# A window-attention block: another order of norms and products in the first chunks, and other last stores

### What is the reference?

```python
def _L0_conv_ref(x, Wqkv, bqkv, Wm, bm, rel_table):   # x (32, 16, 16, 96), already normalised
    B, G, P, D = x.shape                              # P = 16 tokens in a window
    H, DH = 3, 32
    qkv = x @ Wqkv + bqkv
    q, k, v = jnp.split(qkv, 3, axis=-1)
    q = q.reshape(B, G, P, H, DH) * SCALE
    k = k.reshape(B, G, P, H, DH)
    v = v.reshape(B, G, P, H, DH)
    attn = jnp.einsum('bgihd,bgjhd->bghij', q, k)
    bias = rel_table[REL_IDX].reshape(P, P, H).transpose(2, 0, 1)
    attn = jax.nn.softmax(attn + bias[None, None], axis=-1)
    out = jnp.einsum('bghij,bgjhd->bgihd', attn, v)
    out = out.reshape(B, G, P, D)
    return out @ Wm + bm

def _gn(v, G=32, eps=1e-05):
    B_, H_, W_, C_ = v.shape
    g = v.reshape(B_, H_, W_, G, C_ // G)
    m = jnp.mean(g, axis=(1, 2, 4), keepdims=True)
    s = jnp.var(g, axis=(1, 2, 4), keepdims=True)
    return ((g - m) / jnp.sqrt(s + eps)).reshape(v.shape)

x = x + _L0_conv_ref(_gn(x), Wqkv, bqkv, Wm, bm, rel_table)
```

### Which lines change?

In the first five chunks the order of steps on ScalarE, VectorE and TensorE is another. In the loop, VectorE reads the group sums (`group_means`) ahead of the reciprocals. The sum of the last chunk has a tile of its own, `y_last`, and is one operation for each half, from one PSUM bank. The store of the chunk before it is issued by ScalarE.

```diff
@@ -110,6 +110,7 @@
         o_t = sb("o_t", [P, 2, TOK])
         y_out = sb("y_out", [P, 2, NB * C])
         y_sum = sb("y_sum", [P, 2, NB * C])
+        y_last = sb("y_last", [P, NB * C])
 
 
         ps_x = [ps(f"ps_x{i}", [P, NB, P]) for i in range(2)]
@@ -127,7 +128,6 @@
         x_banks = [bank.rearrange("p b t -> p (b t)") for bank in ps_x]
         s_ps = [bank[:, 0:NB * H * PAIR].rearrange("p (g k) -> p g k", k=PAIR) for bank in (ps_s, x_banks[0])]
         y_ps = [bank[:, 0:NB * C] for bank in (ps_y, x_banks[1])]
-        y_half = (y_ps[1], ps_s)
 
         weights_loaded = sem("weights_loaded")
         out_weights_loaded = sem("out_weights_loaded")
@@ -194,12 +194,6 @@
                 return [(0, 0, NB // 2), (1, NB // 2, NB)]
             return [(0, 0, NB)]
 
-        def columns(half):
-
-            if half == 0:
-                return [(0, NB * C)]
-            return [(0, NB * C // 2), (NB * C // 2, NB * C)]
-
         def uses(c, slots):
 
             return 16 * (c // slots + 1)
@@ -235,8 +229,8 @@
 
             def store_half(half):
                 rows = slice(half * P // 2, (half + 1) * P // 2)
-                sp.wait_ge(y_ready, LAST - len(ON_POOL) + 1 + 2 * half)
-                sp.dma_start(out_dram[LAST][rows, :], y_out[rows, LAST % 2, :]).then_inc(y_stored[LAST % 2], 16)
+                sp.wait_ge(y_ready, LAST - len(ON_POOL) + 1 + half)
+                sp.dma_start(out_dram[LAST][rows, :], y_last[rows, :]).then_inc(y_stored[LAST % 2], 16)
 
             def load_pair_rel():
 
@@ -292,7 +286,6 @@
                     spread_v(c)
                 if 0 <= c - 2:
                     store(c - 2)
-            store(LAST - 1)
             store_half(0)
             store_half(1)
             sp.wait_ge(y_stored[0], 16 * (CHUNKS // 2))
@@ -506,16 +499,16 @@
             copy_k0_q(0)
             copy_k2(0)
 
+            copy_k1(1)
             normalised_x(2)
-            copy_k1(1)
             copy_v(1)
+            copy_k2(1)
             exponentials(0)
             copy_k0_q(1)
-            copy_k2(1)
-
+
+            normalised_x(3)
+            copy_k2(2)
             copy_k1(2)
-            copy_k2(2)
-            normalised_x(3)
             copy_k0_q(2)
             exponentials(1)
             copy_v(2)
@@ -540,6 +533,8 @@
             exponentials(LAST)
             for c in ON_POOL:
                 copy_y(c)
+            act.wait_ge(y_pool, len(ON_POOL))
+            nc.scalar.dma_start(out_dram[LAST - 1], y_out[:, (LAST - 1) % 2, :]).then_inc(y_stored[(LAST - 1) % 2], 16)
 
         @block.vector
         def _(dve):
@@ -686,12 +681,9 @@
             def residual_half(half):
                 rows = slice(half * P // 2, (half + 1) * P // 2)
 
-                if half == 0:
-                    dve.wait_ge(y_stored[LAST % 2], uses(LAST - 2, 2))
-                for group, (c0, c1) in enumerate(columns(half)):
-                    dve.wait_ge(y_done, LAST + 1 + half + group)
-                    nc.vector.tensor_tensor(y_out[rows, LAST % 2, c0:c1], y_half[group][rows, c0:c1],
-                                            x_in[rows, LAST % X_SLOTS, c0:c1], ALU.add).then_inc(y_ready, 1)
+                dve.wait_ge(y_done, LAST + 1 + half)
+                nc.vector.tensor_tensor(y_last[rows, :], y_ps[1][rows, :], x_in[rows, LAST % X_SLOTS, :],
+                                        ALU.add).then_inc(y_ready, 1)
 
             make_constants()
             channel_stats(0)
@@ -710,16 +702,16 @@
 
             row_maxima(0)
             less_max(0)
+            group_means(3)
             transpose_exp(0)
             k_last_head(2)
-            group_means(3)
+            channel_stats(4)
             reciprocals(0)
             normalise(0)
             transpose_o(0)
             row_maxima(1)
             less_max(1)
 
-            channel_stats(4)
             residual(0)
             transpose_exp(1)
             row_maxima(2)
@@ -737,9 +729,9 @@
                 residual(c - 4)
                 row_maxima(c - 2)
                 less_max(c - 2)
-                reciprocals(c - 3)
                 if c < CHUNKS:
                     group_means(c)
+                reciprocals(c - 3)
                 normalise(c - 3)
                 transpose_exp(c - 2)
                 if c < CHUNKS:
@@ -886,11 +878,10 @@
                 pe.wait_ge(o_ready, LAST + 1 + half)
                 rows = slice(half * P // 2, (half + 1) * P // 2)
                 o = o_t[:, LAST % 2, :].rearrange("c (b p) -> c b p", b=NB)
-                for group, (c0, c1) in enumerate(columns(half)):
-                    for b in range(c0 // C, c1 // C):
-                        last = nc.tensor.matmul(y_half[group][rows, b * C:(b + 1) * C], o[:, b, rows], w_m_sb[:, :],
-                                                start=True, stop=True, tile_position=(0, half * P // 2))
-                    last.then_inc(y_done, 1)
+                for b in range(NB):
+                    last = nc.tensor.matmul(y_ps[1][rows, b * C:(b + 1) * C], o[:, b, rows], w_m_sb[:, :],
+                                            start=True, stop=True, tile_position=(0, half * P // 2))
+                last.then_inc(y_done, 1)
 
             pe.wait_ge(warm_ready, 1)
             keep_warm(4)
@@ -911,26 +902,26 @@
             v_product(0)
             q_product(0)
 
+            group_stats_product(2)
             k_second_head(1)
-            group_stats_product(2)
             transpose_x(3)
             v_product(1)
             scores(0)
+            group_stats_product(3)
             q_product(1)
 
+            v_product(2)
             transpose_x(4)
-            v_product(2)
-            group_stats_product(3)
             k_second_head(2)
             exp_v(0)
+            q_product(2)
             scores(1)
-            q_product(2)
 
             pe.wait_ge(out_weights_loaded, 16 * 2)
             pe.wait_ge(ones_ready, 1)
             output_product(0)
+            scores(2)
             k_second_head(3)
-            scores(2)
             group_stats_product(4)
             exp_v(1)
             q_product(3)
```

### Where does the old version spend its time?

How to read it: one execution, slowest core, us unless ns; L and a number is a source line. 1 busy time by engine, 2 the same in 40 slices (tenths; PEclk the granted TensorE clock), 3 DMA queues, 4 the chain that set the end, 5 groups by cost and what they waited for, 6 DMA issues and landing times.

```text
span 106.0 us, 3829 instructions
## 1 busy us (share of the span) xinstructions
PE 94.5 (89%) x1410; PEld 76.6 (72%) x1410; DVE 83.4 (79%) x246; ACT 76.5 (72%) x155; POOL 40.8 (38%) x124
## 2 busy tenths in 40 slices
PE   5869997899999999999999999999999999997840
PEld 5756474658888888787888888878787886766730
DVE  6674473599989898989898989889898986778950
ACT  6946849983959687877869595959595959998210
POOL 6933261431506152524233342525161607323330
PEclk9999999999999999999999999999999999999999
DMA  2443652221513434251526151433131323300024
GB/s 73 121 112 125 137 162 75 76 78 33 148 57 78 153 80 152 62 163 45 160 71 176 52 182 33 139 110 114 35 119 25 88 68 93 114 0 6 23 92 114
DMA packets 8647, 9.92 MB, mean 94 GB/s; under 512 B 2643, under 2 KB 8628, under 8 KB 8628
## 3 DMA queue, kind: packets, MB, share of 16 engines
q1 hardware_dynamic: 8628, 9.68, 31.5%
HBM read 3.30 MB, written 3.15 MB: 61 GB/s over the span
## 4 chain that ended last, share of the span: by engine, by line
PE 66%; DVE 12%; issue 7%; ACT 4%; DMA 4%; POOL 2%; DVEq 0%; POOLq 0%; ACTq 0%
PE ps_q L819 12%; PE ps_v L829 11%; PE ps_y L881 11%; PE ps_s L850 10%; PE ps_ok L869 9%; PE ps_x L778 6%; PE ps_ok L800 3%; DMA x_in<-in_x_dram 2%; PE ps_y L789 2%; DVE chan_parts L593 2%; DVE shifted L623 2%; DVE row_max L614 2%; DMA out_dram<-y_out 2%; DVE o_t L657 1%; DVE o_n L650 1%
## 5 line engine op out<-in xcount | busy, mean ns | idle before, releaser
L829 PEld LDWEIGHTS ps_v<-w_qkv_sb,xn_t 128*128 128x128 f32 x128 | 16.6, 191 | 6.9 <-issue 6.2
L495 ACT ACTIVATE expd<-shifted 128x384 f32<-128x384 f32 (+1 forms) x17 | 8.4, 502 | 14.9 <-DVE shifted L623 14.9
L428 ACT ACTIVATE xn_t<-ps_x,shift,rstd 96x256 f32<-96x256 f32 x32 | 16.2, 556 | 3.9 <-POOL shift L353 3.5
L869 PE MATMUL ps_ok<-v_bd,exp_t 128*32 128x132 f32 x384 | 17.6, 276 | 0.9 <-DVE exp_t L634 0.9
L819 PE MATMUL ps_q<-xn_t,w_qkv_sb 128*128 128x512 f32 x32 | 17.9, 641 | 0.0
L334 POOL TENSOR_TENSOR mean_sq<-group_stats 96x2 f32<-96x2 f32 x14 | 2.7, 192 | 38.1 <-DVE group_stats L607 38.1
L829 PE MATMUL ps_v<-w_qkv_sb,xn_t 128*128 128x128 f32 x128 | 17.0, 276 | 0.4 <-ACT v_sb L471 0.4
L881 PE MATMUL ps_y<-w_m_sb,o_t 128*128 128x96 f32 x120 | 16.3, 279 | 0.2 <-DVE o_t L657 0.2
L850 PE MATMUL ps_s<-k_bd,q_t 128*32 128x96 f32 x496 | 13.8, 248 | 2.9 <-POOL k_bd L368 2.1
L881 PEld LDWEIGHTS ps_y<-w_m_sb,o_t 128*128 128x128 f32 x120 | 14.5, 191 | 1.8 <-issue 0.9
L800 PE MATMUL ps_ok<-xn_t,w_qkv_sb 128*32 128x512 f32 x30 | 15.7, 605 | 0.0
(11 more groups left out here) (66 smaller groups left out, 137.7 us busy)
## 6 DMA issues: line engine op xcount, KB each, us to landing
x_in<-in_x_dram SPq DMA_DIRECT2D x16, 192.0 KB, 2.5
out_dram<-y_out SPq DMA_DIRECT2D x15, 192.0 KB, 2.1
v_bd<-v_sb SPq DMA_DIRECT2D x56, 49.5 KB, 2.0
k_bd<-k_bd SPq DMA_DIRECT2D x1, 192.0 KB, 3.2
out_dram<-y_out SPq DMA_DIRECT2D x2, 96.0 KB, 2.4
k_bd<-k_bd SPq DMA_DIRECT2D x1, 180.0 KB, 3.6
pair_rel<-in_L_conv_rel_table_dram SPq DMA_DIRECT2D x8, 1.2 KB
w_qkv_sb<-in_L_conv_Wqkv_dram SPq DMA_DIRECT2D x1, 108.0 KB
```

Source lines behind the costliest of these rows:

```text
L428: last = nc.scalar.activation(dst, src, ACT.Identity, bias=shift[:, par, i:i + 1], scale=rstd[:, par, i:i + 1])
L829: last = nc.tensor.matmul(ps_v[:, b, :], xn_t[:, par, b * P:(b + 1) * P], w_qkv_sb[:, 2 * C - D:3 * C], start=True, stop=True)
L869: last = nc.tensor.matmul(ps_o[h * D:(h + 1) * D, b, :, :], exp_t[:, par, b, h, :], v_bd[:, par, :, b, h, :], start=True, stop=True, tile_ ...
```

### How long did it take before?

| what | value |
|---|---|
| time, median of 3 runs | 107.76 us (107.61 to 107.81) |
| profiled execution, its time | 107.67 us |
| profiled execution, its span | 106.0 us |
| TensorE matmul busy | 94.5 us (89%) |
| VectorE busy | 83.4 us (79%) |
| ScalarE busy | 76.5 us (72%) |
| GpSimd busy | 40.8 us (38%) |
| granted TensorE clock | full in all 40 slices |
| chain that ended last | 66% TensorE, 12% VectorE, 7% issue, 4% ScalarE, 4% DMA, 2% GpSimd |

### What happened to the run time?

Change in run time: -1.5%.

| | before | after |
|---|---|---|
| time, median of 4 runs | 107.78 us (107.61 to 108.03) | 106.38 us (106.20 to 106.45) |
| ratio after / before | | 0.9852, 95% interval 0.9815 to 0.9890 |
| span of the profiled execution | 106.0 us | 104.5 us |

The kernel is 1.40 us faster. The forecast was 2.8 us, and 106.38 lies just above the range's upper end of 106.3.

A forecast was written before the change was run, and what follows sets the result against it. The prediction took a ring to bound the kernel's middle, through group sums, VectorE, GpSimd's steps and key copy, and scores, with TensorE busy almost throughout. Start 1.2, loop 1.0 and end 0.6 sum to 2.8 us: 107.76 to 104.9 us, range 103.6 to 106.3.

The forecast's parts named there:

- Start, 1.2 us forecast: First chunks: third normalisation 0.9 us, fourth 2 to 3 us earlier, TensorE's gaps fewer; 1.2 us reaches the loop.
- Loop, 1.0 us forecast: Loop: means start 0.13 to 0.19 us sooner, scores' 0.19 us wait nearly goes; 0.1 us off eleven periods, 1.0 us.
- ScalarE's chain: Loop: chain of about 5.4 us from the scores to ScalarE's normalisation, close behind, so the whole wait isn't won.
- The way to the other side: Loop: later reciprocals delay VectorE's transposed output 0.15 us a chunk, output products wait, start's gain dissolves: 108.2 us; slower 0.04.
- End, 0.6 us forecast: Last stores: own tile ends a 0.58 us wait, other store on ScalarE's queue; last issue ends 103.0, not 103.7 us.

### Why was the prediction right in its direction and twice too large?

The forecast was 2.8 us, from 107.76 to 104.9 us: 1.2 us at the start, 1.0 in the loop, 0.6 at the end. The main cause of the 1.40 us that came is the start. With the new order of the first five chunks alone the kernel took 106.75 us against 107.83 us, 1.08 us less. With the loop's change alone it took 107.82 us, which can't be told from before, and with the end's change alone 107.64 us, 0.2 us less; the three add up to 1.3 us. (In the sums, eleven times 0.1 us is 1.1 and not 1.0 us, and 107.76 less 2.8 is 104.96; neither matters here.)

- **Start, 1.2 us forecast: right.** It was argued that moving the group sums and means up starts the third normalisation some 0.9 us and the fourth 2 to 3 us earlier, and that TensorE then fills its gaps. They started 0.89 and 2.72 us earlier, the loop's first q product 1.53 us earlier, and from the loop's second scores product on 1.17 us was left. From 10 us to that q product TensorE ran the same 219 matmuls in both kernels and stood idle 1.32 us before and 0.33 us after, so most of the gain is gaps that were filled.
- **Loop, 1.0 us forecast: the step that failed.** The prediction took 0.1 us off each of eleven periods, because the means would be read 0.13 to 0.19 us sooner and ScalarE's chain, put at about 5.4 us beside a period of 5.5, left 0.1 us to win. Two things were wrong. First, the means came hardly sooner to GpSimd: GpSimd's first step began 0.72 us behind the start of the group sums' product in the kernel before, and 0.69 us behind it in the kernel after. VectorE's read-out started 0.38 us behind that product instead of 0.47 us, 0.09 us sooner, but took 161 ns where it had taken 99 ns behind the reciprocals, so it ended only 0.03 us sooner. Secondly, the period isn't set by a ring over one chunk with slack beside it (a ring is a path from an instruction back to its next turn, and the period can't be shorter than it). In the kernel after it is set by one over two chunks, which was also the longer of the two before, if by only 0.03 us a chunk (5.52 against 5.49 us): from the scores over VectorE's differences and ScalarE's copies to the second key head's product, 6.29 us in both kernels, and from there over the group sums and GpSimd's key copy to the scores, 4.74 us before and 4.71 us after. That is 11.03 and 11.00 us for two chunks, so 5.52 and 5.50 us a chunk and 0.2 us over the loop, which is what the traces show. ScalarE's chain is the first half of that ring, not a chain of its own with 0.1 us of slack. Shortening this half bears it out: with one ScalarE copy put ahead of the exponentials, into time in which ScalarE waits, the period fell to 5.43 us and the time from 106.38 to 105.72 us.
- **The way to the other side: its mechanism came, its price didn't.** It said that the reciprocals, now behind the means, would make output products wait for VectorE in all periods. They wait in ten, 2.3 us in all at the weight loads. But this way, 4.65 us from the second key head to the scores in a run whose GpSimd way was shortened by one step, is no longer than GpSimd's 4.71 us, so by itself it costs nothing that shows. That the two ways are so close is also why leaving out that GpSimd step with its wait, 0.37 us, shortened two chunks by only 0.06 us. Moving VectorE's transposition of the exponentials out of the output's way took the output's wait away and left the period at 5.50 us, as GpSimd's way and ScalarE's half of the ring were still there.
- **End, 0.6 us forecast: the issues right, the gain mis-sized.** The last issue ended 0.63 us earlier, beyond what the rest of the kernel had gained. With the end's change alone it ended at 103.00 us, as forecast, 0.71 us earlier, but the time fell by only 0.2 us, because the last two stores landed 2.8 to 2.9 us after their issue where they had taken 2.4 us. Until the change the third store was issued ahead of them on the same queue; now its issue stands between theirs, on ScalarE's queue, and it lands 3.0 us later. The Trainium skill (DMA: Bandwidth & Descriptors, "Issuing engines are not separate DMA queues") says that transfers started by ScalarE, SyncE or GpSimd run on the same 16 DMA engines and interleave, and that issuing from several saves only the issue time. The trace agrees as far as it goes: the issue time was saved, and most of it was given back at the landings. That the third store beside them is the reason is not shown. No run left it out; with the old end in place the halves took 2.4, 2.6 and 2.7 us in three kernels; and in one kernel with the new end, whose third store was issued 0.55 us behind the first half instead of 0.27 us, they took 2.5 us and the third 2.3 us. So the cause of the longer landing stays open.

### What carries over to other kernels?

The wait that the profile names is the one that ended last in its stretch; what it is worth is bounded by the whole ring that it stands in. In a software pipeline a ring can close only after two iterations: waits that alternate between odd and even iterations, or a period that stays while the named wait changes, are its signs. Follow one such ring through the timeline from an instruction to the same instruction two iterations on, add up each engine's part, and look for a member that stands behind a wait but needn't. A new order ahead of a steady loop keeps what it gains only if the loop can start earlier as a whole; here 1.17 of 1.37 us was kept.

### What did the runs show that was not expected?

- The same small reduction on VectorE (96x4 out of 96x8) took 99 ns behind the reciprocal and 161 ns ahead of it, in all ten loop periods of each kernel, and gave back most of the earlier start. With the loop's change alone it took 161 ns too, with the start's alone 99 ns. The records of neighbours on VectorE overlap here: in the kernel before, this one begins at 59.39 us, and the reciprocal's (59.22 us, 0.25 us long) ends at 59.47.
- A wait of 2.3 us in all at the output product could be taken away without any gain in time (106.42 us with the exponentials' transposition moved, 106.38 us with the wait). ScalarE, for whose normalised x TensorE waited only 1.1 us in all, was worth 0.66 us when one of its copies was put earlier (105.72 against 106.38 us).
